# A fused layer with FP4 feed-forward and attention: the maxima's scores handed over one PSUM bank at a time over four slots, in place of two banks at a time over two slots

## The edit

A step of scores fills one bank instead of two, and the steps go over four slots (banks 0, 1, 2, 3 in turn) instead of two. A step thus holds half the heads, and there are 44 steps of scores instead of 22, each with a reduce and a semaphore signal of its own. The transposition of a tile's maxima takes one of the four slots instead of one of the two. `streams(n)` and `maxima(n)` call two steps of scores, or one of maxima, in the places where `stream(n)` and `maximum(n)` stood, so that the order of the work on each engine stays. The matmuls are the same, in the same order.

```diff
-SM_SLOTS = 2
+SM_SLOTS = 4
+BANKS_A_STEP = 2
 SM_PER_BANK = [4, 2, 1, 1]
@@ maximum_stream
     for qt in ORDER:
-        heads = 2 * SM_PER_BANK[qt]
+        heads = SM_PER_BANK[qt]
         for n, h0 in enumerate(range(0, HEADS, heads)):
             steps.append(("scores", qt, h0, heads))
-            if n == 0 and late:
+            if n == BANKS_A_STEP - 1 and late:
                 steps.append(("maxima", late.pop()))
+def round_ends():
+    ends, n = [0], 0
+    while ends[-1] < len(STREAM):
+        n = ends[-1]
+        ends.append(n + (BANKS_A_STEP if STREAM[n][0] == "scores" else 1))
+    return ends
+
+ROUNDS = round_ends()
@@
         def sm_bank(at):
-            return 2 * (at % SM_SLOTS)
+            return at % SM_SLOTS
@@ maximum(at), DVE
-                    each_bank, keys = heads // 2, (qt + 1) * P
-                    scores = PS[:, bank:bank + 2, 0:each_bank * keys].rearrange("p b (h s) -> p b h s", h=each_bank)
-                    to = nmax[:, qt, h0:h0 + heads].rearrange("p (b h) -> p b h", b=2)
-                    nc.vector.tensor_reduce(to, scores, AX.X, ALU.max, negate=True).then_inc(s_smr, 1)
+                    scores = PS[:, bank, 0:heads * (qt + 1) * P].rearrange("p (h s) -> p h s", h=heads)
+                    nc.vector.tensor_reduce(nmax[:, qt, h0:h0 + heads], scores, AX.X, ALU.max, negate=True).then_inc(s_smr, 1)
+            def maxima(n):
+                for at in range(ROUNDS[n], ROUNDS[n + 1]):
+                    maximum(at)
@@ DVE's program: maximum(n) becomes maxima(n) everywhere
-            maximum(0)
+            maxima(0)
             attn_x_hat(1)
-            maximum(1)
-            maximum(2)
+            maxima(1)
+            maxima(2)
...
@@ stream(at), TensorE
-                keys, each_bank = (qt + 1) * P, heads // 2
+                keys = (qt + 1) * P
@@
-                    to = PS[:, bank + n // each_bank, n % each_bank * keys:(n % each_bank + 1) * keys]
+                    to = PS[:, bank, n * keys:(n + 1) * keys]
                     queries = Q[0:MAX0, h0 + n, qt * P:(qt + 1) * P]
                     if qt < UNIT:
-                        if n % each_bank == 0:
-                            masks = later[:, PAIR - keys:PAIR].unsqueeze(1).to_broadcast([P, each_bank, keys])
-                            nc.tensor.matmul(PS[:, bank + n // each_bank, 0:each_bank * keys].rearrange("p (h s) -> p h s", h=each_bank),
+                        if n == 0:
+                            masks = later[:, PAIR - keys:PAIR].unsqueeze(1).to_broadcast([P, heads, keys])
+                            nc.tensor.matmul(PS[:, bank, 0:heads * keys].rearrange("p (h s) -> p h s", h=heads),
                                              ident_bf[:, :], masks, start=True, stop=False)
-                        last = nc.tensor.matmul(to, queries, K[0:MAX0, 0, 0:keys], start=False, stop=n % each_bank == each_bank - 1)
+                        last = nc.tensor.matmul(to, queries, K[0:MAX0, 0, 0:keys], start=False, stop=n == heads - 1)
+            def streams(n):
+                for at in range(ROUNDS[n], ROUNDS[n + 1]):
+                    stream(at)
@@ TensorE's program: stream(n) becomes streams(n) everywhere
-            stream(0)
+            streams(0)
             place(4)
-            stream(1)
+            streams(1)
...
```

More of the change, by code:

```diff
@@ L807, in _ @@
             q_part3(3)
-            for at in range(3, 17):
-                maximum(at)
-            maximum(17)
+            for n in range(3, 17):
+                maxima(n)
+            maxima(17)
             y_normalize(0)
-            maximum(18)
+            maxima(18)
             attn_residual(0)
-            maximum(19)
+            maxima(19)
             y_normalize(1)
@@ L819, in _ @@
             moments(3)
-            maximum(20)
+            maxima(20)
             attn_residual(1)
-            maximum(21)
+            maxima(21)
             variance(3)
-            maximum(22)
+            maxima(22)
             x_hat(4)
-            maximum(23)
+            maxima(23)
             quantize_x("amax", 2)
-            maximum(24)
+            maxima(24)
             quantize_x("scale", 2)
-            maximum(25)
+            maxima(25)
             dve.wait_ge(s_attn, 2)
@@ L1122, in _ @@
             place(6)
-            stream(2)
+            streams(2)
             queries_keys_values(1)
             place(7)
-            stream(3)
-            stream(4)
+            streams(3)
+            streams(4)
             k_transposed(1)
@@ L1130, in _ @@
             place(9)
-            stream(5)
+            streams(5)
             place(10)
-            stream(6)
+            streams(6)
             place(11)
-            stream(7)
-            stream(8)
+            streams(7)
+            streams(8)
             scores(0, first)
-            stream(9)
+            streams(9)
             scores(0, second)
             place(12)
-            stream(10)
+            streams(10)
             scores(1, first)
-            stream(11)
+            streams(11)
             scores(1, second)
             place(13)
-            stream(12)
+            streams(12)
             values_weighted(0)
@@ L1149, in _ @@
             place(14)
-            stream(13)
+            streams(13)
             scores(2, second)
-            stream(14)
+            streams(14)
             place(15)
-            stream(15)
+            streams(15)
             values_weighted(1)
-            stream(16)
-            stream(17)
+            streams(16)
+            streams(17)
             y_transposed(0)
@@ L1160, in _ @@
             yn_transposed(0)
-            stream(18)
+            streams(18)
             project(0)
-            stream(19)
+            streams(19)
             scores(3, first)
             y_transposed(1)
-            stream(20)
+            streams(20)
             scores(3, second)
             yn_transposed(1)
-            stream(21)
+            streams(21)
             project(1)
             scores(4, first)
-            stream(22)
-            stream(23)
+            streams(22)
+            streams(23)
             scores(4, second)
             values_weighted(3)
-            stream(24)
+            streams(24)
             scores(5, first)
-            stream(25)
+            streams(25)
             scores(5, second)
```

## What the kernel has to compute

```python
def attention(x, Wc_down, Wq_up, Wkv_up, Wc_proj):        # 16 heads of 8, one key and value head for all
    latent = x @ Wc_down
    q = (latent @ Wq_up).reshape(B, T, 16, 8)
    kv = latent @ Wkv_up
    k, v = kv[..., :8], kv[..., 8:]
    att = einsum('bthd,bsd->bhts', q, k) / sqrt(8)
    att = softmax(where(causal, att, -inf))
    return einsum('bhts,bsd->bthd', att, v).reshape(B, T, C) @ Wc_proj

def ffn(x, w_gate, w_up, w_down):                          # each operand quantized to FP4 in blocks of 16
    h = silu(fp4_linear(x, w_gate)) * fp4_linear(x, w_up)
    return fp4_linear(h, w_down)

x = x + 0.5 * ffn(layernorm(x), ...)
x = x + attention(layernorm(x), ...)
x = x + 0.5 * ffn(layernorm(x), ...)
```

## Where the time went without the edit

| | |
|---|---|
| time, median of 3 runs | 125.8 us (125.09 to 125.91) |
| time of the profiled execution | 126.03 us |
| its span on the slowest core (core 5) | 124.5 us |
| spans of the 8 cores | 122.1 to 124.5 us |
| busy: TensorE / DVE / ScalarE / GpSimd | 95.9 / 89.8 / 60.7 / 13.4 us |
| L692, the reduces of the first pass | 22 of them, 24.4 us busy, 6.9 us idle before them |
| chain that ended last: TensorE / DVE / ScalarE | 49% / 17% / 11% |

### Profiler output for the unedited kernel

The page is one execution under the profiler, slowest core; times in us unless marked ns, Lnnn a source line. Parts: engine busy times, 40 slices in busy tenths (PEclk is TensorE's granted clock), DMA queues, the critical chain, the costliest instruction groups (busy, mean ns, idle before and its releaser), DMA issues.

```text
span 124.5 us, 2276 instructions; the slowest of 8 cores (122.1 to 124.5 us)
## 1 busy us (share of the span) xinstructions
PE 95.9 (77%) x597; PEld 50.8 (41%) x597; DVE 89.8 (72%) x249; ACT 60.7 (49%) x128; POOL 13.4 (11%) x27
## 2 busy tenths in 40 slices
PE   0493199987896969976989989797899866897672
PEld 0130143553563745644455446433325314643331
DVE  4039898796989367796776959787866968686850
ACT  3000724416271764893696624647876892013320
POOL 6404950000002001000000000011000020100000
PEclk9999756999999999999999999999999999999998
DMA  1899100000000000000000000000000000000000
GB/s 26 190 206 180 37 0 3 0 0 0 0 3 0 5 0 3 0 5 3 3 0 0 5 3 0 0 5 2 6 0 0 0 5 0 21 21 3 0 21 21
DMA packets 3739, 2.41 MB, mean 19 GB/s; under 512 B 656, under 2 KB 3728, under 8 KB 3728
## 3 DMA queue, kind: packets, MB, share of 16 engines
q1 hardware_dynamic: 3200, 2.02, 8.3%
q10 hardware_dynamic: 528, 0.26, 0.8%
HBM read 0.94 MB, written 0.26 MB: 10 GB/s over the span
## 4 chain that ended last, share of the span: by engine, by line
PE 49%; DVE 17%; issue 13%; ACT 11%; DMA 5%; POOL 1%; DVEq 1%; SPq 0%; ACTq 0%; POOLq 0%
PE PS L909 7%; DMA w_raw<-w_gate_up 5%; PE PS L1055 5%; PE PS L932 4%; DVE nmax L692 4%; PE PS L1039 4%; PE PS L933 3%; PE PS L1043 3%; ACT PR L419 3%; PE PS L1019 3%; PE PS L948 3%; PE PS L980 2%; DVE h_round L580 2%; PE PS L942 2%; PE PS L1017 2%
## 5 line engine op out<-in xcount | busy, mean ns | idle before, releaser
L692 DVE TENSOR_REDUCE nmax<-PS 128x2 f32<-128x1024 f32 (+3 forms) x22 | 24.4, 1123 | 6.9 <-PE PS L1019 4.4
L909 PE MATMUL PS<-ident_bf 128*128 128x512 bf16 x85 | 24.8, 439 | 5.6 <-POOL ident_bf L319 4.9
L419 ACT ACTIVATE PR<-PS 128x512 f32<-128x512 f32 x40 | 21.8, 597 | 8.7 <-PE PS L1039 6.7
L909 PEld LDWEIGHTS PS<-ident_bf 128*128 128x128 bf16 x85 | 8.8, 109 | 16.6 <-issue 10.9
L306 POOL TENSOR_TENSOR rstd<-var,minus_half 128x1 f32<-128x1 f32 (+2 forms) x7 | 5.0, 709 | 93.0 <-DVE var L550 93.0
L1055 PE MATMUL PS<-PR,V 128*32 128x512 f32 x80 | 10.5, 604 | 0.0
L403 ACT CAST Q<-PS 48x512 bf16<-48x512 f32 x16 | 8.9, 582 | 1.5 <-PE PS L980 1.4
L1019 PE MATMUL PS<-K,Q 112*128 112x384 bf16 (+1 forms) x32 | 8.8, 297 | 0.0
L948 PE MATMUL PS<-wT,hqT 128*128 128x128 f32 x48 | 6.7, 282 | 2.0 <-ACT hqT L383 2.0
L383 ACT COPY hqT<-PS 128x384 f32<-128x384 f32 x8 | 3.7, 481 | 9.0 <-PE PS L942 9.0
L932 PE MATMUL PS<-wT,xqT 128*128 128x352 f32 x16 | 6.4, 483 | 2.1 <-ACT xqT L371 2.0
(11 more groups left out here) (126 smaller groups left out, 170.0 us busy)
## 6 DMA issues: line engine op xcount, KB each, us to landing
Q<-mask_row SPq DMA_DIRECT2D x1, 1024.0 KB, 10.0
w_raw<-w_gate_up SPq DMA_DIRECT2D x1, 320.0 KB, 4.7
X<-x ACTq DMA_DIRECT2D x1, 256.0 KB, 7.0
out<-X SPq DMA_DIRECT2D x4, 64.0 KB, 1.6
w_raw<-w_down SPq DMA_DIRECT2D x1, 176.0 KB, 7.1
Q<-n_part SPq DMA_DIRECT2D x8, 4.0 KB, 1.7
wproj<-wc_proj SPq DMA_DIRECT2D x1, 64.0 KB, 6.2
w_raw<-w_gate_up SPq DMA_DIRECT2D x1, 32.0 KB, 6.7
```

Source lines behind the costliest of these rows:

```text
L419: nc.scalar.activation(PR[:, u % PR_SLOTS, hg, :], PS[:, st_bank(at), :], ACT.Exp, scale=SCALE).then_inc(s_exp, 1)
L692: nc.vector.tensor_reduce(to, scores, AX.X, ALU.max, negate=True).then_inc(s_smr, 1)
L909: nc.tensor.matmul(PS[:, bank, :].rearrange("p (n c) -> p n c", c=P), ident_bf[:, :], ident_bf[:, :].unsqueeze(1).to_broadcast([P, 4, P]), ...
```

## Forecast, written ahead of the run

It took TensorE to bound the kernel from 46 to 85 us. Gains of 0.7 + 0.15 us less about 0.1 gave 0.75 us, so 125.8 - 0.75 = 125.05 us; predicted 125.0 us, range 124.0 to 126.0.

## Measured

The kernel now needs 0.69% less time.

| | before | after |
|---|---|---|
| time, median of 8 runs each | 125.21 us (124.70 to 125.91) | 124.45 us (123.91 to 124.98) |
| ratio of the two | | 0.9931, 95% interval 0.9903 to 0.9959 |
| time of the profiled execution | 126.03 us | 124.1 us |
| its span on the slowest core | 124.5 us (core 5) | 122.4 us (core 6) |
| spans of the 8 cores | 122.1 to 124.5 us | 119.2 to 122.4 us |

The changed kernel is 0.69% faster by the ratio, which is 0.86 us of 125.21; the two medians lie 0.76 us apart. Two executions of the edited kernels further down that stood apart from the rest, one of 144.58 us and one of 125.65 us, count in no ratio.

The account below looks back on a forecast made before the run.

Parts of the forecast that it names:

- where DVE and TensorE waited for each other: At 54 to 60 us, DVE idles 0.83 us for scores, TensorE 0.38 and 0.80 us for reduces; about 0.7 us goes.
- the time of a further reduce: In DVE's first pass, 22 more reduces add an estimated 0.06 to 0.07 us each, about 1.5 us, nearly all in idle time.
- the bank that a maxima step leaves free: At 56.35 us, scores can begin about 0.45 us earlier, as a maxima step takes one bank instead of two.
- carried 0.7 us past this point unhindered: The transposition at 58.98 us and the second pass behind it move up with DVE's saved wait, about 0.7 us.
- the head start is kept but hardly grows: From 60 to 85 us TensorE's own work sets the pace; the last reduce ahead of the last transposition gains 0.1 to 0.2 us.
- About 0.1 us: Loss from the added reduces' fixed costs where DVE is on the path, about 0.1 us.
- 0.85 and 0.1: Gains of 0.7 us at 54 to 60 us plus 0.15 us later, less about 0.1 us of fixed costs.
- The rival: Reduce backlog before y's normalization; exponentials take back 0.7 us, all 1.5 us shows: 127.3 us; chance 0.07 of over 1% slower.

## Afterwards

### Why the prediction had the right size, and which of its steps were wrong

**The outcome.** The prediction said 0.75 us faster, within 1%; it came to 0.86 us, 0.69%. That the two are so close is luck: a core that keeps its clock is 1.70 us faster, and about half of that is missing from the time, because the clock of the slowest cores drops behind the change, which the prediction did not have; with TensorE's waits ahead of that drop filled, the kernel was 1.44 us faster than before by its ratio of 0.9885. The main cause is that DVE starts on the first of two banks while TensorE still fills the second: with a signal per bank but DVE held back until both are written, the path from the first transposition of k's parts to the last transposition of maxima is 40.02 us, with DVE let loose 38.75 us; it was 40.20 us before. (k's parts are the bf16 terms that K is made of; their first transposition comes just ahead of the first scores.)

**Right: where DVE and TensorE waited for each other.** The prediction named DVE's wait of 0.83 us for scores and TensorE's waits of 0.38 and 0.80 us behind the reduces. After the change the first two are gone and the third is 0.51 us, and the second transposition of maxima starts 1.21 us earlier. What it left out is what came earlier: DVE's waits of 0.95 and 0.73 us for the scores of its first reduces fell to 0.51 and 0.23 us, and 0.41 of the 1.21 us are there at the first transposition of maxima. It also had the time of a further reduce right: 0.06 to 0.07 us each, against 2.46 to 2.48 us for four of 512 elements where two of 1024 took 2.34 to 2.36 us.

**Wrong in its reason: the bank that a maxima step leaves free.** The prediction let the scores start 0.45 us earlier because a maxima step takes one bank in place of two, though TensorE idled only 0.38 us ahead of them. With one bank a step, but a maxima step taking two of the four slots again, the lengths were the same to 0.01 us, and the time was 0.9941 of before where it is 0.9931 with one. The freed bank brings the scores ahead of the second transposition forward by 0.33 us, and TensorE then waits 0.33 us longer for the reduces. What counts is that each bank returns after its own reduce, and that the reduces are through earlier. Rotating groups of matmuls through different PSUM banks so that the reading of one overlaps the matmuls of the next is what the Trainium skill advises ("Perfetto Trace Analysis", section "Optimizing Tensor Performance", Matmuls). The runs agree: with the same four banks, DVE's reading of one during the matmuls of the next was worth 1.94 us. One bank more or less at the maxima steps made no difference.

**Missed: the DMA behind the second transposition.** The head start of 1.21 us falls to 0.46 us at the next matmul, because the second pass needs the first tile's maxima in Q. DVE has them ready 12.07 us after the first transposition of k's parts on the slowest core, only 0.25 us sooner than before, for they hang on the first reduces and not on the ones that moved most. The DMA takes its 1.73 us, and TensorE idles 0.84 us for it. The prediction carried 0.7 us past this point unhindered.

**The step that failed: "the head start is kept but hardly grows" from 60 to 85 us.** It grew from 0.46 us to 1.45 us. The prediction took a TensorE busy 11.17 of 12 us for one whose own work sets the pace all the way, and read DVE's time as hidden. But TensorE waits for DVE in this stretch too: 0.78 us for the last reduces ahead of the last transposition of maxima, 0.31 us for the normalization of y and 0.20 us for a bank. After the change these are 0.61, 0.16 and no wait, so 0.52 of the 0.99 us; the other half lies in smaller gaps and shifts for which the profile names no wait. From the first scores of the second pass to the last transposition of maxima it took 25.24 us before, 25.67 us with the reduces split and both sides handing over in pairs, 24.52 us with DVE starting on each bank besides, and 24.25 us in the changed kernel.

**The cost was sized too low.** "About 0.1 us" where DVE is on the path: with the reduces split and nothing else changed, the last transposition of maxima comes 0.75 us later than before and the kernel takes 1.010 of the time, though cores that keep their clock are only 0.50 us later at the end (78.29 against 77.79 us). So the early handover gains 2.20 us in this part (40.95 to 38.75 us) and the split takes 0.75 of it; the prediction had 0.85 and 0.1.

**Not seen: the clock behind the change.** On a core that keeps its clock the whole path is 1.70 us shorter, 77.79 to 76.09 us. On 3 of 8 cores of the profiled execution, the slowest among them, TensorE's granted clock fell to 0.5 (1.2 GHz in place of 2.4) at about 100 us, after waits of 0.94 and 0.68 us, and those cores took 1.25 us longer. The same waits stand in the kernel before, at 99.7 to 102 us on core 0, where no core dropped. The change moves them 1.4 us earlier against the first transposition of k's parts, and the work between is the same. With filler matmuls in both waits no core dropped and the time was 123.59 us, 0.9885 of before. That the clock gate of TensorE passes half the pulses or all, by how busy the engine has been, is in the Trainium skill ("TensorE: Matmul & The Clock Gate", section "Part 1: The HAM clock gate"); the trace agrees with its two levels at these drops. Why the place in time makes the drop so much more likely, the runs do not show. That it does, they do, with one profiled execution each: of eight cores none dropped before and none with DVE held back, where the waits come 0.2 us earlier than before; three dropped in the changed kernel, three with banks returned in pairs (1.2 us earlier) and four with a maxima step of two slots (1.4 us earlier), but also two with the split alone, where they come 0.75 us later. A mean clock below 0.96, which in the profiles at full clock only cores with a drop somewhere in the middle had, is found on 23 of 64 cores after and on 16 of 200 before; it does not tell where the drop lay.

**The rival.** The prediction's other side was that the exponentials would take the gain back and DVE's added time of 1.5 us would all show, 127.3 us. ScalarE's exponentials did not: the one wait of TensorE for them that the profile names between the first scores of the second pass and the last transposition of maxima is 0.3 us before and after. Of the added time 0.75 us did show where the handover was not made earlier.

### What to carry to other kernels

A handover through PSUM is worth making finer where the reader waits for the writer's last matmul and the writer then waits for the reader: the reader's early start was worth 1.94 us here, the earlier return of buffers 0.26 us on top. Price the extra instructions by the chain they stand in and not by the reader's idle time: 22 further reduces, 1.2 us of DVE's busy time (24.4 to 25.6 us), cost 0.75 us, though DVE idled 2.8 of 12 us. And look behind a gain: a DMA took 0.75 us of it at once, and a drop of TensorE's clock took 1.25 us on the slowest cores, which five matmuls of filler brought back.

### What the runs showed of the hardware

- The tail from the transposition of the last normalized y to the last matmul's end was 17.56 us on every core before and 17.29 to 17.31 us on every core of all builds with 44 reduces that kept its clock, the one with only the reduces split too. So 0.25 us of the 1.70 us comes with the split and not with the earlier handover. It lies in one gap of DVE's issue, between two instructions that the change does not touch. The chain that ended last, for core 5 before and core 0 after:

```profile
112.05 0.40 issue
112.45 0.30 DVE h_rec L571
```

```profile
108.50 0.15 issue
108.65 0.29 DVE h_rec L584
```

  What moves with the 22 added instructions to close it was not looked into.
- Whether the clock drops near the end hung on little more than the place in time: the same waits of 0.94 and 0.68 us, with the same work around them, gave it on 0 of 8 profiled cores before, 3 of 8 after, and on none of 8 where the waits were filled.
- The change also took a drop away. Two of 8 profiled cores before, and two of 8 with the split alone, fell to a granted clock of 0.5 at 54 to 55 us, where TensorE waits 0.38 to 0.87 us at a time for the reduces, and lost 0.8 to 1.1 us; no core did in the five kernels in which DVE starts early or banks return early (one profiled execution each). How often it came in the other executions is not known, so what this adds to the gain in time is not either.
